# A scan that takes its initial value from its own output, in a stack of token mixers

**Trace summary.** The page is one execution under the profiler, slowest core; times in us unless marked ns, Lnnn a source line. Parts: engine busy times, 40 slices in busy tenths (PEclk is TensorE's granted clock), DMA queues, the critical chain, the costliest instruction groups (busy, mean ns, idle before and its releaser), DMA issues.

```text
span 1147.3 us, 19850 instructions
## 1 busy us (share of the span) xinstructions
PE 1017.4 (89%) x7274; PEld 729.0 (64%) x7274; DVE 913.0 (80%) x1666; ACT 580.5 (51%) x1417; POOL 866.2 (75%) x970
## 2 busy tenths in 40 slices
PE   2458799999998999989998999989999999989873
PEld 2344467676766777666766677666776767666662
DVE  3347989898988888978987888978989898877721
ACT  1345455546474746546473745547464746553312
POOL 1224788889797888879796888879798888896661
PEclk9669899999999999999999999999999999989987
DMA  7000000001000000001000000001000000000000
GB/s 250 1 0 19 19 1 19 20 1 38 1 19 21 19 19 19 19 2 37 1 19 21 19 19 19 19 2 32 7 19 20 20 19 1 20 1 20 1 19 19
DMA packets 20062, 24.13 MB, mean 21 GB/s; under 512 B 1693, under 2 KB 18698, under 8 KB 19850
## 3 DMA queue, kind: packets, MB, share of 16 engines
q1 hardware_dynamic: 19978, 22.91, 6.0%
HBM read 14.52 MB, written 8.39 MB: 20 GB/s over the span
## 4 chain that ended last, share of the span: by engine, by line
PE 70%; DVE 18%; issue 6%; ACT 3%; POOL 2%; DMA 0%; SPq 0%; POOLq 0%; DVEq 0%; ACTq 0%
PE qkv_ps L394 32%; PE tp L462 9%; PE acc L446 7%; PE acc L470 6%; PE acc L418 5%; DVE QK L1320 5%; DVE Y L1243 4%; PE tp L403 4%; PE tp L428 3%; DVE BS L1216 2%; DVE X L1288 2%; PE acc L454 1%; PE acc L477 1%; PE tp L410 1%; PE tp L381 1%
## 5 line engine op out<-in xcount | busy, mean ns | idle before, releaser
L962 POOL TENSOR_TENSOR PV<-V,PR 128x1536 f32<-128x1536 f32 x128 | 352.7, 2761 | 42.0 <-DVE PR L1344 41.6
L1320 DVE TENSOR_TENSOR QK<-K,qkv_ps 128x1536 f32<-128x1536 f32 x128 | 219.7, 1745 | 35.3 <-PE qkv_ps L394 30.8
L1327 DVE TENSOR_REDUCE SC<-QK 128x24 f32<-128x1536 f32 x128 | 221.0, 1738 | 0.0
L970 POOL TENSOR_TENSOR PV<-PV 128x512 f32<-128x512 f32 x128 | 162.3, 1273 | 4.7
L462 PE MATMUL tp<-identity,PV 128*128 128x128 f32 x1024 | 134.4, 277 | 22.4 <-DVE carry L1247 18.8
L394 PE MATMUL qkv_ps<-W_HI,DHI 128*128 128x512 f16 x384 | 147.0, 383 | 2.4 <-DVE QK L1320 1.2
L394 PE MATMUL qkv_ps<-W_LO,DHI 128*128 128x512 f16 x384 | 147.1, 383 | 0.0
L394 PE MATMUL qkv_ps<-W_HI,DLO 128*128 128x512 f16 x384 | 147.0, 383 | 0.0
L462 PEld LDWEIGHTS tp<-identity,PV 128*128 128x128 f32 x1024 | 119.0, 143 | 42.7 <-issue 22.5
L470 PE MATMUL acc<-W_OUT_HI,OT_HI 128*128 128x256 f16 x512 | 139.6, 273 | 0.1
L470 PE MATMUL acc<-W_OUT_LO,OT_HI 128*128 128x256 f16 x512 | 139.6, 273 | 0.0
(11 more groups left out here) (151 smaller groups left out, 2340.7 us busy)
## 6 DMA issues: line engine op xcount, KB each, us to landing
X<-in_x SPq DMA_DIRECT2D x16, 512.0 KB, 3.9
out_x<-X SPq DMA_DIRECT2D x16, 512.0 KB, 2.8
PV<-in_w_qkvT SPq DMA_DIRECT2D x3, 1024.0 KB, 12.0
FFN<-in_w_v SPq DMA_DIRECT2D x1, 1024.0 KB, 5.9
V<-in_w_outT SPq DMA_DIRECT2D x1, 768.0 KB, 6.8
W_FFN<-in_w_ffnT SPq DMA_DIRECT2D x1, 335.0 KB, 3.5
WO_A<-in_o_wT SPq DMA_DIRECT2D x1, 256.0 KB, 3.0
V<-in_w_outT SPq DMA_DIRECT2D x1, 256.0 KB, 8.6
```

The costliest lines, as they stand in the source:

```text
L962: pool.tensor_tensor(PV[:, i, :, :].rearrange("p j (g d) -> p j g d", g=HH), V[h][:, :, :].rearrange("p j (g d) -> p j g d", g=HH), PR[h][ ...
L970: pool.tensor_tensor(PV[:, i, 1, :], PV[:, i, 1, :], PV[:, i, 2, :], ALU.add).then_inc(pv_added[h], 1)
L1320: dve.tensor_tensor(QK[i % 2][:, :, :], K[h][:, :, :], qkv_ps[QKV_BANK[g]][:, None, :].broadcast_to([P, NKEY, FH]), ALU.mult).then_inc(qkv ...
L1327: summed[i % 2] = mark(dve.tensor_reduce(SC[h][:, i, 1:4, :], QK[i % 2][:, :, :].rearrange("p j (g d) -> p j g d", g=HH), AX.X, ALU.add))
```

**Timings so far.**

- median of three runs: 1147.93 us (1147.83 to 1148.51)
- profiled execution, own time: 1149.12 us
- its span: 1147.3 us
- TensorE matmul busy: 1017.4 us, 89%
- VectorE busy: 913.0 us, 80%
- GpSimd busy: 866.2 us, 75%
- ScalarE busy: 580.5 us, 51%
- share of TensorE in the chain that ended last: 70%
- share of VectorE in it: 18%
- mean granted TensorE clock: 0.957

**Task.**

```python
x = x + attn_a(layernorm(x));  x = x + ffn(layernorm(x))
x = x + attn_b(layernorm(x));  x = x + ffn(layernorm(x))
# attn_a: 16 heads of 16 channels, along the 2048 tokens
S   = sigmoid(log_decay) * S + kh[:, :, None] * v_t[:, :, None, :]
o_t = einsum('hd,bhdv->bhv', qh, S)
return (o * rsqrt(mean(o * o) + EPS) * norm_weight) @ o_w.T
# attn_b: attention over the 4 sequences for each token, 16 heads of 64
# ffn: a matmul, and one of four low-rank branches picked by a router
```

**Modification.** The tile `carry` goes. Each scan reads its initial value from the last column of its own output in `Y`, as the scan of the block before left it; that column is set to zero once at the start. The copy goes, the eight scans no longer count up `dve_step`, and the last scan signals `scanned`.

```diff
-        carry = sb("carry", [P, ND, S])
...
-                mark(dve.memset(carry[:, :, :], 0.0))
+                mark(dve.memset(Y[:, :, :, P - 1:P], 0.0))
...
                 for s in range(S):
                     for c in range(ND):
-                        a = mark(dve.tensor_tensor_scan(
+                        a = dve.tensor_tensor_scan(
                             Y[:, c, s, :], decay[:, c:c + 1].broadcast_to([P, P]),
-                            tp[:, c, s * P:(s + 1) * P], carry[:, c, s:s + 1], ALU.mult, ALU.add))
-                dve.wait_ge(dve_step, a)
-                dve.tensor_copy(carry[:, :, :], Y[:, :, :, P - 1]).then_inc(scanned, 1)
+                            tp[:, c, s * P:(s + 1) * P], Y[:, c, s, P - 1:P], ALU.mult, ALU.add)
+                a.then_inc(scanned, 1)
```

**Effect.** Faster: a run takes 2.7% less time than it did.

| | before | after |
|---|---|---|
| median | 1147.88 us (1147.54 to 1148.51, 4 runs) | 1116.55 us (1115.50 to 1120.22, 4 runs) |
| span of the profiled execution | 1147.3 us | 1114.8 us |
| TensorE matmul busy | 1017.4 us, 89% | 1009.6 us, 91% |
| VectorE busy | 913.0 us, 80% | 875.2 us, 79% |
| GpSimd busy | 866.2 us | 866.2 us |

The ratio is 0.9732, 95% interval 0.971 to 0.9755: 31.3 us or 2.7% faster. The copies' own records added up to about 38 us (14 of 2.67 to 2.70 us, two of 0.17), and VectorE's busy time fell by 37.8 us.

The account below looks back on a forecast made before the run. TensorE was taken to set the pace where the change acts, waiting for VectorE. Waits of 18.8, about 4 and 2 us removed make 25 us, so 1147.9 - 25 = 1123 us, range 1117 to 1131 us.

Parts of the forecast that it names:

- The copy's length is not work, but a wait for GpSimd: VectorE's 128x8 copy in nearly every slot: 2.70 us, 0.17 at best, held up until GpSimd's 2.76 us product is over.
- Earlier signal, earlier release of `tp`, and the rest is slack: Per slot: `scanned` and `tp` come 2.7 us earlier, TensorE's waits of 1.47 and 0.24 us go, 1.0 us becomes slack.
- a new chain behind the 1.7 us: Within a slot: another chain, GpSimd's products before the transposes, could take over within the 1.7 us and make the gain smaller.
- 1.7 us a slot: TensorE's gain per slot: its waits of 1.47 us for the copy and 0.24 us before the L403 transposes both go.
- The sum, 25 us: Whole kernel: 18.8 us of waits on the copy in 13 slots, about 4 before L403, 2 in the first slots.
- the single wait of 6.7 us in an early slot: TensorE's wait in the first slots: at most the copy's 2.7 us of it would go, of which 2 us were taken.
- The granted clock as a risk: TensorE's clock, 0.957 on average, might fall to 0.93 on an engine that idles less, which would give 1156 us.

**Why the prediction was right, and where it fell short.**

**The main cause.** In 14 of 16 slots of the kernel before, VectorE's copy of 128x8 elements was held up for 2.70 us by a GpSimd instruction that had started some 0.09 us ahead of it, and TensorE, which waits for VectorE, lost 2.07 us by it: without the hold a slot of 62.57 us takes 60.50, where the granted clock doesn't fall. Taking the copy out brought 31.3 us (1147.88 to 1116.55 us). With the copy kept but GpSimd's product made to wait for it, the copy took 0.17 us and the kernel 1119.70 us; with the copy replaced by a reduction of one element, 0.17 us and 1119.24 us; with the copy out but a useless one put in the same place, 2.70 us again and 1150.25 us. These three ran beside the kernel before at 1147.13 us.

**The copy's length is not work, but a wait for GpSimd: right.** It was read from the fact that the copy ends with GpSimd's product, and from its least time of 0.17 us, which the trace of before has in the two slots in which GpSimd was idle at that moment. It is shown from both sides: another instruction in the copy's place isn't held, and the copy isn't held when GpSimd's product comes behind it. What the two engines contend for, no run here shows; the runs show that the kind of VectorE's instruction and the order of the two decide.

**Earlier signal, earlier release of `tp`, and the rest is slack: right.** The prediction said that both waits of TensorE in the slot would go. They did: 13 waits of 18.8 us in all and 13 of 3.6 us. The early signal alone is not enough. With the change and a useless copy that held VectorE up as before, the wait of 1.47 us went from the first transposes and turned up before the second, where 0.24 us became 1.90 us. Nor was there a new chain behind the 1.7 us: in such a slot TensorE waits for neither GpSimd nor ScalarE and is busy in 60.50 of a slot's 60.50 us.

**1.7 us a slot: too small, and this is the step that missed.** A slot lost 2.07 us. The prediction took the idle times in the trace, 1.47 and 0.24 us, for the whole cost of the two waits. But a matmul's record here is 0.27 us long while the next one starts 0.11 us after it in a full stream; so before each wait the last 0.16 us of a record count as busy although no matmul starts in them. The last matmuls before the two sets of transposes in the kernel before:

```profile
563.88 0.27 PE L470 MATMUL acc<-W_OUT_HI,OT_LO 128*128 128x256 f16 x1
...
569.04 0.27 PE L470 MATMUL acc<-W_OUT_HI,OT_LO 128*128 128x256 f16 x1
```

Before the first transposes the last matmul started at 563.88 and the next one at 565.62; in a full stream it would have been 563.99, a loss of 1.63 us. Before the second they are 569.04 and 569.55, a loss of 0.40 us. Together 2.03 us, against 2.07 measured. So some 0.33 us of "busy" time a slot vanished with no work taken out, 4.3 of the 7.8 us by which TensorE's busy time fell. Another 1.8 us lie between the first scans of the first two blocks, where the granted clock was 0.67 before and 0.73 after; the rest wasn't followed up. The Trainium skill, "TensorE: Matmul & The Clock Gate", section "Part 2: What happens when you issue a matmul", tells of a matmul's last part overlapping the next one in a stream, which agrees with the 0.27 us records at 0.11 us spacing here.

**The sum, 25 us: 6 us too small.** The two spans differ by 32.5 us. For the two short waits in 13 slots the prediction had 23 us. From the first scan of the first of these slots to the end the kernel became 27.8 us shorter: 13 x 2.07 = 26.9, and 0.9 us that are the sum of differences both ways (a slot gained between 1.1 and 3.6 us around a fall of the clock) and weren't settled. This is most of the 6 us. For the single wait of 6.7 us in an early slot the prediction had 2 us. That wait gave 0.7 us, as TensorE then waited for ScalarE, but its slot became 2.8 us shorter (55.99 to 53.23): TensorE's wait of 1.3 us for VectorE's product `QK` in that slot, which the prediction hadn't counted, went too, and the rest stands beside a granted clock of 0.91 before and 0.94 after. The last 2.0 us lie ahead of that slot, 1.6 of them between the first scans of the first two blocks (50.04 and 48.43 us). Kernels that keep the carry have both values there (50.36 us with the reduction, 48.41 us with GpSimd's product made to wait), so that they can't be credited to the change. The predicted 1123 us was 6.5 us above the median, and the median lay 0.5 us under the low end of its range, 1117 us.

**The granted clock as a risk: it didn't come.** It was 0.957 before and 0.962 after in the profiled executions, and 0.955 in one of the four runs of the change, the one of 1120.22 us; nothing near the 0.93 that the prediction feared.

**What to carry to other kernels.**

A tiny VectorE instruction with a long record may be a wait and not work: compare its least and its median time (here 171 and 2696 ns), and look on the timeline for a GpSimd instruction that ends when it does. A copy in such a place can be cut out, made an instruction that isn't held (a `tensor_reduce` over one element here), or kept in front of GpSimd's instruction by a wait on GpSimd (0.36 us in the slot looked at); each brought 27 to 31 us. To price a wait of TensorE, take the distance between starts of matmuls, less their spacing in a full stream, and not the idle time that the profile prints: with two short waits a slot the difference was a fifth.

**What the runs showed of the hardware beside that.**

In these runs the hold was all or nothing and turned on when the copy started. A copy that started at most 0.035 us ahead of a GpSimd product of 2.77 us, or together with it, took 0.15 us, one 0.08 to 0.12 us behind it 2.70 us; nothing in between was tried. The stride did not matter (8 contiguous elements of a spare tile or 8 at a distance of 128 both took 2696 ns in the median). VectorE's products with one input in PSUM ran beside GpSimd's instructions at their full pace: in the kernel before, a product of 128x1536 took 1.74 us in the median beside them, and 1.75 us in the three places where GpSimd was idle. A scan that takes its initial value from the last column of its own output costs the same as one that takes it from another tile: 455 and 454 ns in the median.
